# A new order of attention's steps on four engines of one core

### Which function is being tuned?

```python
def layer(x, ctx):
    q, k, v = layernorm(x) @ Wq.T + bq, ctx @ Wk.T + bk, ctx @ Wv.T + bv   # 16 heads of 32
    q, k = rope(q), rope(k)
    p = softmax(where(causal, q @ k.T / sqrt(32), -inf))
    x = x + (p @ v) @ Wo.T + bo
    h = act_qdq(layernorm(x))            # 16-bit steps of one scale per tensor
    up, gate = act_qdq(h @ Wup.T), act_qdq(h @ Wgate.T)       # 4-bit weights
    gate = act_qdq(gate * u16(sigmoid(gate)))
    return x + act_qdq(gate * up) @ Wdown.T
```

### Which lines change?

It reorders the steps in PE's, ACT's and DVE's strings (POOL's stays), and moves the steps that find the scales of later context sets (`MX`, `sumc`, `scale`) to other places. In SyncE's loop the load of the residual input (`load_res`) goes ahead of the load of x, and the store of `x2` ahead of two other transfers. Every step does the same work as before. On PE, `S3` now stands right behind `XT0+2`, ahead of `PV1`, `WT` and `O1-1`; on ACT, `exps3` stands ahead of `pte2`.

```diff
--- before.py
+++ after.py
@@ -71,12 +71,12 @@
         return part if pattern is None else part.rearrange(pattern, **axes)
 
 
-PE_LINE = ("S0 PT3-1 V1 YT0-2 PV3-1 QK3 S1 PT0 QK0+1 PV0 YT1-2 S2 O0-1 PT1 QK1+1 XT0+2 O1-1 WT PV1 S3 PT2 XT1+2 "
-           "QK2+1 V0+1 PV2")
-ACT_LINE = ("xn2_0-2 Vev0 pte3-1 exps0 xn2_1-2 othi3-1 xn0+2 ytev0-2 Vev1 raw3 pte0 exps1 othi0 cthi0+2 cthi1+2 "
-            "raw0+1 ytev1-2 exps2 pte1 xthi0+2 raw1+1 whi othi1 pte2 exps3 xthi1+2 xn1+3 raw2+1 othi2")
-DVE_LINE = ("otlo2-1 max0 rope2 wqb recip0 wqc otlo3-1 ctlo1+1 peak-2 max1 rope3 bn0+3 recip1 bn1+3 otlo0 max2 "
-            "x2_0-1 ctlo0+2 recip2 rope0+1 xtlo0+2 x2_1-1 wlo otlo1 max3 rope1+1 recip3 xtlo1+2 wqa+1")
+PE_LINE = ("S0 PT3-1 YT0-2 QK3 PV3-1 V1 S1 PT0 YT1-2 QK0+1 PV0 S2 O0-1 PT1 QK1+1 XT0+2 S3 PV1 WT O1-1 PT2 "
+           "QK2+1 PV2 XT1+2 V0+1")
+ACT_LINE = ("xn2_0-2 xn0+2 Vev0 xn2_1-2 pte3-1 exps0 ytev0-2 othi3-1 raw3 cthi0+2 Vev1 pte0 exps1 raw0+1 othi0 "
+            "ytev1-2 exps2 pte1 raw1+1 xthi0+2 cthi1+2 othi1 whi exps3 pte2 raw2+1 othi2 xthi1+2 xn1+3")
+DVE_LINE = ("otlo2-1 ctlo1+1 max0 wqb peak-2 bn0+3 recip0 rope2 otlo3-1 max1 wqc rope3 recip1 bn1+3 max2 otlo0 "
+            "x2_0-1 rope0+1 recip2 ctlo0+2 xtlo0+2 max3 otlo1 wlo x2_1-1 rope1+1 recip3 wqa+1 xtlo1+2")
 POOL_LINE = "stat+2 stat2-2 norm3-1 norm0 wdeq res-1 norm1 norm2"
 GATE_STEPS = ("wqa", "wqb", "wqc", "wdeq", "WT", "whi", "wlo")
 
@@ -131,14 +131,14 @@
              "scale1 scale2 bn1+2 bn0+2 lo4 recip0 ctlo1+1 max1 xtlo1+1 ctlo0+1 xtlo0+1 rope2 recip1 rope3 max2 "
              "otlo0 rope0+1 recip2 lo5 max3 otlo1 xtlo0+2 xtlo1+2 scale3 bn1+3 bn0+3 recip3 rope1+1 ctlo0+2")
 POOL_BEGIN = "stat+1 norm0 stat+2 norm1 norm2"
-SUM_AT = (("raw", 0), ("raw", 1))
+SUM_AT = (("xthi", 0), ("othi", 0))
 LATE_SETS = [(2 * k - 3, k) for k in range(2, BATCH // 2)]
-PE_AFTER = {(i, "PT", 2): [("MX", 2 + k, 0)] for i, k in LATE_SETS}
+PE_AFTER = {(i, "QK", 2): [("MX", 2 + k, 0)] for i, k in LATE_SETS}
 ACT_AFTER = {}
 for i, k in LATE_SETS:
     ACT_AFTER[i, SUM_AT[0][0], SUM_AT[0][1]] = [("sumc", 0, 2 * k)]
     ACT_AFTER[i, SUM_AT[1][0], SUM_AT[1][1]] = [("sumc", 0, 2 * k + 1)]
-DVE_AFTER = {(i, "max", 3): [("scale", 2 + k, 0)] for i, k in LATE_SETS}
+DVE_AFTER = {(i, "xtlo", 1): [("scale", 2 + k, 0)] for i, k in LATE_SETS}
 PE_AFTER[BATCH - 1, "PV", 2] = [("Ob", 0, BATCH - 1), ("Ob", 1, BATCH - 1)]
 PE_AFTER[BATCH, "PT", 3] = [("Oc", 0, BATCH - 1), ("Oc", 1, BATCH - 1)]
 DVE_AFTER[BATCH - 1, "recip", 3] = [("dnorm", 3, BATCH - 1)]
@@ -344,21 +344,21 @@
             load_c(4)
             load_x(3)
             for i in range(BATCH + 2):
+                if 1 <= i <= BATCH:
+                    load_res(i - 1)
                 if i >= 1 and i + 3 < BATCH:
                     load_x(i + 3)
-                if 1 <= i <= BATCH:
-                    load_res(i - 1)
                 if GATE_LAG <= i < IC + GATE_LAG:
                     load_w(i - GATE_LAG)
-                if i + 5 < BATCH:
-                    load_c(i + 5)
+                if 1 <= i <= BATCH:
+                    sp.wait_ge(x2_ready, TT * i)
+                    sp.dma_start(x2_tiles[i - 1], x2[:, :, :]).then_inc(x2_stored, 16)
                 if 1 <= i - GATE_LAG <= IC:
                     u = i - GATE_LAG
                     await_free(sp, "WT", 0, u)
                     sp.dma_start(io["w_parts"][u - 1], parts[:, :, :, :]).then_inc(parts_stored, 16)
-                if 1 <= i <= BATCH:
-                    sp.wait_ge(x2_ready, TT * i)
-                    sp.dma_start(x2_tiles[i - 1], x2[:, :, :]).then_inc(x2_stored, 16)
+                if i + 5 < BATCH:
+                    load_c(i + 5)
             sp.wait_ge(x2_stored, 16 * BATCH)
             sp.wait_ge(parts_stored, 16 * IC)
```

### Where does the old version spend its time?

The page is one execution under the profiler, slowest core; times in us unless marked ns, Lnnn a source line. Parts: engine busy times, 40 slices in busy tenths (PEclk is TensorE's granted clock), DMA queues, the critical chain, the costliest instruction groups (busy, mean ns, idle before and its releaser), DMA issues.

```text
span 1459.9 us, 26532 instructions
## 1 busy us (share of the span) xinstructions
PE 1361.1 (93%) x10084; PEld 779.4 (53%) x10084; DVE 1181.3 (81%) x1921; ACT 966.2 (66%) x2027; POOL 361.9 (25%) x454
## 2 busy tenths in 40 slices
PE   5899999999999999989999999999999319999999
PEld 5667777777766677654444444444444104444444
DVE  7978899999999988866888887888899998655441
ACT  7988989898989888764422224999889883222200
POOL 1555555555555555510111110000000000000000
PEclk9999999999999999999999999999999759999999
DMA  6011111212211111144333333766789999666632
GB/s 254 30 59 59 67 73 74 73 74 73 74 68 47 56 45 45 56 148 161 107 136 117 129 118 137 253 242 242 253 309 321 405 394 358 226 234 237 219 101 87
DMA packets 101567, 224.89 MB, mean 154 GB/s; under 512 B 8768, under 2 KB 21184, under 8 KB 99776
## 3 DMA queue, kind: packets, MB, share of 16 engines
q1 hardware_dynamic: 100864, 219.00, 42.1%
q10 hardware_dynamic: 576, 4.19, 0.8%
HBM read 140.32 MB, written 82.84 MB: 153 GB/s over the span
## 4 chain that ended last, share of the span: by engine, by line
PE 33%; DVE 10%; issue 6%; ACT 5%; DMA 2%; SPq 0%; POOL 0%; POOLq 0%; ACTq 0%; DVEq 0%
PE ffn_banks L1322 17%; PE ffn_banks L1300 16%; DVE qg L1647 4%; ACT qg L1434 2%; DVE ffn_peaks L1524 2%; DMA ffn_ring<-gates_dram 2%; ACT ffn_ring L1438 1%; ACT ffn_rest L1379 1%; DVE ffn_rest L1645 1%; DVE ffn_ring L1625 1%; DVE ffn_rest L1624 0%; DVE ffn_wide L1517 0%; DMA signs_dram<-qg 0%; ACT ffn_ring L1362 0%; DVE ffn_rises L1522 0%
## 5 line engine op out<-in xcount | busy, mean ns | idle before, releaser
L1300 PE MATMUL ffn_banks<-ffn_wide,ffn_rest 128*128 128x512 f16 x2304 | 498.6, 379 | 1.4 <-DVE ffn_wide L1517 1.4
L1300 PEld LDWEIGHTS ffn_banks<-ffn_wide,ffn_rest 128*128 128x128 f16 x2304 | 225.5, 98 | 274.4 <-issue 2.0
L1322 PE MATMUL ffn_banks<-ffn_rest,ffn_wide 128*128 128x512 f16 x1152 | 248.8, 379 | 0.8 <-DVE ffn_wide L1682 0.8
L647 ACT ACTIVATE qg<-score_banks,neg_max 128x128 f32<-128x128 f32 (+1 forms) x512 | 208.4, 463 | 5.0 <-DVE neg_max L518 5.0
L1322 PEld LDWEIGHTS ffn_banks<-ffn_rest,ffn_wide 128*128 128x128 f16 x1152 | 112.6, 98 | 136.8 <-DVE ffn_wide L1682 1.1
L421 POOL TENSOR_TENSOR qg<-qg,per_sum 128x256 f32<-128x256 f32 x127 | 110.1, 867 | 232.7 <-DVE per_sum L522 232.7
L1477 ACT ACTIVATE ffn_u_steps<-ffn_ring,ffn_scales 128x1024 int16<-128x1024 f32 x48 | 55.0, 1148 | 151.3 <-DMA ffn_ring<-ups_dram 133.6
L1379 ACT ACTIVATE ffn_rest<-ffn_banks,ffn_row_back 128x1024 f32<-128x1024 f32 x66 | 72.8, 1104 | 90.4 <-PE ffn_banks L1300 86.8
L423 POOL TENSOR_TENSOR qg<-qg,per_sum 128x512 f32<-128x512 f32 x127 | 132.6, 1044 | 0.0
L647 ACT ACTIVATION_READ_ACCUMULATOR qg<-score_banks,neg_max 128x1 f32 x512 | 128.6, 251 | 0.0
L656 ACT ACTIVATE pt<-ring_banks 128x512 f32<-128x512 f32 x128 | 72.5, 622 | 30.1 <-PE ring_banks L798 30.1
(11 more groups left out here) (204 smaller groups left out, 2659.6 us busy)
## 6 DMA issues: line engine op xcount, KB each, us to landing
ffn_ring<-ups_dram SPq DMA_DIRECT2D x44, 512.0 KB, 5.9
ups_dram<-ffn_rest SPq DMA_DIRECT2D x42, 512.0 KB, 3.7
ffn_wide<-ups_dram SPq DMA_DIRECT2D x13, 1024.0 KB, 14.0
gates_dram<-ffn_rest SPq DMA_DIRECT2D x24, 512.0 KB, 2.6
ffn_ring<-gates_dram SPq DMA_DIRECT2D x24, 512.0 KB, 4.8
signs_dram<-qg SPq DMA_DIRECT2D x24, 512.0 KB, 4.5
qg<-signs_dram SPq DMA_DIRECT2D x48, 256.0 KB, 7.5
ffn_rest<-w_parts_dram SPq DMA_DIRECT2D x36, 256.0 KB, 4.5
```

What stands on the lines that cost most here:

```text
L647: last = act.activation(prob[:, s % 2, h, lo:hi], score_banks[:, h, lo:hi], ACT.Exp, bias=neg_max[:, s % 2, part, h:h + 1], accum_out=row_ ...
L1300: last = pe.matmul(banks[:, pair_of(s), half, :], w[:, m % 2, wp, c, :], xq[:, xp, n, c, :], start=(k == 0), stop=(k == 3 * DC - 1))
L1322: last = pe.matmul(down_banks[:, g % 2, t, :], oq[:, g % 2, op, m, t * P:(t + 1) * P], w_down[:, wp, wk, c], start=(start and k == 0), sto ...
```

### How fast was the old version?

| | us |
|---|---|
| median of 3 runs (lowest to highest) | 1462.25 (1461.57 to 1467.53) |
| the profiled execution's own time | 1461.69 |
| span in the profile of that execution | 1459.9 |
| PE busy over the span | 1361.1 (93%) |
| DVE, ACT, POOL busy over the span | 1181.3, 966.2, 361.9 |

### What happened to the run time?

Change in run time: +0.37%.

The kernel after takes 1469.45 us (median of 13 runs, 1467.05 to 1471.89), the kernel before in the same comparison 1463.32 us: a ratio of 1.0037, with a 95% interval of 1.0027 to 1.0046. The forecast was 1458.5 us.

The account below looks back on a forecast made before the run. The prediction took TensorE to set attention's pace, busy 491.2 of 500 us, with only idle time to win. 1462.25 less about 4 us, mostly group 1's wait, gave 1458.5 us, with 8 chances in 10 for 1451 to 1466.

Parts of the forecast that it names:

- the chain from scores to normalisation: Group 0's second half on TensorE: same members and TensorE work beside it in both orders, so its 0.29 us wait stays.
- The earlier load of the residual: GpSimd's 22.0 us wait before group 1's normalisation: issuing the load earlier removes most of TensorE's second-half wait, 3 to 5 us.
- The moved scores and exponentials of group 3: S3 and exps3 loosen the step to the next round's S0; little to win, as that wait is only 1.6 us.
- The strongest way to be slower: S3 takes others' cover, group 2's copies stand behind exponentials: TensorE stalls 0.6 us in each of 16 rounds, about 1470 us.
- The end of the pipeline: Where attention's pipeline drains, the change could add or take some 3 us.
- a gain of 4 us: Whole kernel: 1462.25 less about 4 us gives 1458.5 us, 0.3% faster; slower by over 0.5% had chance 0.10.

### Why was the prediction wrong?

**The main cause.** On VectorE the change moved two steps to where they hold up GpSimd's normalisation of the probabilities, for which TensorE waits. rope2 (the rotary product for group 2, over 1024 columns) now stands right behind the reciprocal that releases the normalisation of group 0. wqc (VectorE's last step for a unit of feed-forward weights, which releases `wdeq` on GpSimd) now stands behind the maxima of group 1, and GpSimd takes `wdeq` and the residual's addition ahead of norm1, the normalisation of group 1. With these two steps put back and all else of the change left in, the kernel took 1453.66 us, against 1469.45 us with the whole change and about 1463 us before it: the pair costs 15.8 us (14.9 us, if each kernel is set against the kernel before as measured beside it), and the rest of the change is worth some 9 us. In the kernel after, GpSimd's first normalising product of group 0 took 1.49 us beside rope2's product, against 0.89 us before, and TensorE waited 0.82 us for that group in nearly every round, against 0.29 us. In the rounds that prepare a weight unit either limit hides the other: with rope2 put back alone the kernel took 1464.92 us, and the wait had moved from group 0 to group 1 (0.94 us in each of rounds 4 to 14), as the late wqc kept GpSimd from starting norm1 in time; with wqc put forward alone it took 1473.18 us, as TensorE still waited 0.81 us for group 0, and wqc, now beside GpSimd's products, took 1.22 us instead of 0.43 and made VectorE late itself. Only both together cut the round from 37.80 to 36.78 us.

**For group 0, the forecast said, the chain from scores to normalisation has the same members and the same TensorE work beside it, so half of the waits stay as they are.** This is the step that failed: the wait that was to stay at 0.29 us rose to 0.82 us. The chain did keep its members, but a member's length hung on what VectorE did at that moment, which the forecast didn't look at. The trace of the kernel before already showed it. There GpSimd's product over 256 columns took 0.61 us in some places, 0.89 and 1.06 us in others, and 1.49 us for group 2 in each of rounds 1 to 14, beside the rotary product rope0 of the next element, which stood right behind group 2's reciprocal:

```profile
316.03 1.49 POOL L421 TENSOR_TENSOR qg<-qg,per_sum 128x256 f32<-128x256 f32 x1 [3.00 <-DVE per_sum L522]
```

From round 4 to 14 TensorE did not wait for group 2, so this cost nothing. The change put rope0 ahead of that reciprocal (the product for group 2 fell to 1.01 us) and rope2 behind the reciprocal of group 0: it moved the same hold-up to a group that TensorE does wait for. The Trainium skill's page "SBUF — State Buffer", section "Who interferes with whom", says that a VectorE instruction with two inputs in SBUF contends with a GpSimd instruction that reads SBUF, while one with at most one such input, outside its two-port modes, does not. The traces agree: 1.49 us beside a product of two SBUF tiles, and 0.61 us beside batch statistics and, with rope2 put back, beside a maximum over 1024 columns, which read one. The 0.89 us fell beside a conversion from int16 that reads one tile as well; whether it ran in a two-port mode, no trace here shows.

**The earlier load of the residual was to remove most of group 1's wait, 3 to 5 us.** Half right. GpSimd's wait for that load fell from 22.0 to 2.0 us, and TensorE's wait for group 1 went. But SyncE's new order, which the forecast named for it, was not needed: with the old order put into the kernel of 1453.66 us it took 1454.39 us, within the spread of both. There the residual's load was issued 0.7 us after the start of S0 in spite of its old place, against 8.8 us in the kernel before (301.30, with S0 at 292.51). It follows the load of x, which waits until ScalarE has read the last x; ScalarE now takes up that step ahead of S0 (0.80 us, done at 289.40) and took it behind the exponentials of group 0 before (done at 300.84). ScalarE's new place for it was not run alone, nor SyncE's new order with ScalarE's old one. And the place won on GpSimd was given back at once: wqc, now behind the maxima, let `wdeq` start late and run for 1.96 us instead of 1.04, beside the rotary product of group 3.

**The moved scores and exponentials of group 3 were to win little.** Right for the full rounds, where no wait of the next round's scores or of the copies behind those exponentials shows. The strongest way to be slower that the forecast named, a stall of 0.6 us in each of 16 rounds because the copies of group 2 stand behind those exponentials, did not come: the last round alone shows it, where group 2's multiplication by V waited 1.57 us against 0.88 us before. The second half of the round put into the kernel before by itself took 1466.49 us, 4.0 us more, with 0.6 us in each round that also sums up a context set. There ScalarE's sum still stood ahead of its copy of the next x, and VectorE's step on that copy, with the maxima of group 3 behind it, came 1.1 us later than in the other rounds; in the whole change the sum stands behind the copy, and that step comes equally early in both.

**The end of the pipeline could add or take some 3 us.** The size held: attention's end took 2.9 us longer. Some 0.8 us of it go with TensorE's clock in the profiled execution. Behind a wait of 2.15 us ahead of group 2's scores in the last full round (S2) the granted clock was 0.57 on average from 613 to 617 us, where the lower of its two levels, 1.2 GHz, is 0.50; from that S2 to the last transposition of attention TensorE took 32.1 us. With both VectorE steps put back the clock stayed at 1.00 behind the same wait of 2.15 us, and the same stretch took 31.3 us. So the wait alone does not bring the dip, and why it came is open. The rest is mostly longer waits: the one ahead of that S2 was 1.55 us before, and that of group 2's multiplication by V grew by 0.7 us.

**The size.** The forecast summed a gain of 4 us and no loss. The gain was there and larger: with the two VectorE steps put back the same change ran at 1453.66 us, some 9 us below the kernel before. How it splits was read from rows and not run alone: the waits of both groups are gone, and one of GpSimd's products of group 0 fell from 1.06 us beside the context's split to 0.61 us beside statistics. The loss, 15.8 us, was missing from the sum.

### What carries over to other kernels?

When steps of one engine are reordered, look at what will run beside the short links of the critical chain on another engine, not only at the chain's members: here a product of two SBUF tiles beside GpSimd's normalisation lengthened it by 0.6 us in each round, on the way of an engine that is 98% busy. Look there in the trace of before for the same instruction at different lengths, and at which of them the busiest engine waits for. Here it paid to put what reads one SBUF tile (reductions, statistics) behind the step that releases GpSimd, and the two-input product ahead of it; a conversion from int16 was no such filler. And undo suspects in pairs as well as alone: these two moves undone alone gave -4.5 and +3.7 us, both together -15.8 us.

### What did the runs show of the hardware?

The hold-up between VectorE and GpSimd goes both ways, and who began first shows in the lengths. GpSimd's product over 256 columns took 0.61, 0.89, 1.06 or 1.49 us, by its neighbour on VectorE. In the kernel after, its 1.49 us began at 302.36, 0.17 us after rope2's product, which ended at 303.38; from there it took 0.47 us, less than the 0.61 us it needs alone, as if it had stood still until then. The other way round, VectorE's rope product beside the residual's addition took 2.35 to 2.73 us instead of 1.22, and its conversion from int16 1.22 us instead of 0.43 beside a product over 512 columns. In the rows read here of GpSimd's 0.89, 1.06 and 1.49 us, its `wdeq` of 1.96 us and these three of VectorE, the one held up ended 0.46, 0.47, 0.47, 0.90, 1.08, 1.08 and 0.29 us behind the other's end: each time 0.14 to 0.15 us less than it takes alone. The same page of the Trainium skill, in its section "SBUF: two separate sides", calls this an exclusive lock, which whoever starts first holds for the whole instruction; the lengths agree but for these 0.14 us. Even a GpSimd instruction on two columns rose: the first one of the layer norm's statistics had a mean of 0.687 us after, against 0.234 us before.
